# Expert gates spread over partitions by DMA through DRAM in fp32 instead of by selection matmuls and copies

## What was changed

The gate matrix stays fp32. Its tile is laid out expert-major, one fp32 transpose turns it to 128 rows (16 experts times 8 token tiles), ScalarE copies it, and SyncE stores the 64 KB to a DRAM tensor `moe_rows` (`gates_out`). From there broadcasting DMAs (`gates_in`) write each half (512 tokens) of all eight pairs to SBUF, each row repeated to 64 partitions: 128 partitions x 8 x 512 fp32, 2 MB for each half and b, in a part for two pairs and one for six. Their room is that of tiles that are free by then: the keys `ks` of the causal attention and its `probs`. The `gates` matmuls, their copies, the bf16 splits of gates and of b2, the `sel` constant and three of the 22 steps of the top-2 chain go; the bias product in `joined` is one fp32 matmul instead of three bf16 ones. `weigh` waits for its part of the load. The step lists of all engines are laid out anew, over the whole kernel; the list of SyncE also holds the stores and loads of the attention behind (`c0.stack`, `c0.fetch`), among which the gate loads of b = 1 stand.

```diff
--- before.py
+++ after.py
@@ -862,24 +862,24 @@
                  max_total=plan.before[-1], pv_done=pv_done, pv_total=STEPS * NB)
-def moe_phase(nc, ctx, mem, banks, misc, norm, H, item, io, h_ready, banks_free, gates_free):
+def moe_phase(nc, ctx, mem, banks, misc, norm, H, item, io, h_ready, banks_free, ws):
     E = 16
-    ENDS, PAIRS, NTOP = 32, 16, 22
-
-    zb, yb, wb = banks[:, 0:2, :], banks[:, 2:4, :], banks[:, 6, :]
+    ENDS, PAIRS, NTOP = 32, 16, 19
+
+    zb, yb = banks[:, 0:2, :], banks[:, 2:4, :]
     short = misc.bank
     mo = short[:, 0:4 * C].rearrange("p (i c) -> p i c", i=4)
     w1f, w1r, w1p, b1, w2 = mem["w1f"], mem["w1r"], mem["w1p"], mem["b1"], mem["w2"]
-    b2f, b2r, b2p = mem["b2f"], mem["b2r"], mem["b2p"]
+    b2 = mem["b2"]
     gwf, gwr, gwp, gb, rev = mem["gwf"], mem["gwr"], mem["gwp"], mem["gb"], mem["rev"]
-    sel, ii, gamma, beta, identb = mem["sel"], mem["ii"], mem["gamma"], mem["beta"], mem["identb"]
+    ii, gamma, beta, ident, identb = mem["ii"], mem["gamma"], mem["beta"], mem["ident"], mem["identb"]
     logit, logit2, hit, tmp = mem["logit"], mem["logit2"], mem["hit"], mem["tmp"]
-    gate, top, gparts, gt = mem["gate"], mem["top"], mem["gparts"], mem["gt"]
-    hs, ws, yw, yt = mem["hs"], mem["ws"], mem["yw"], mem["yt"]
+    gate, top, gt = mem["gate"], mem["top"], mem["gt"]
+    hs, yw, yt = mem["hs"], mem["yw"], mem["yt"]
     y, ysq, ystat = mem["y"], mem["ysq"], mem["ystat"]
     def sem(n):
@@ -890,14 +890,18 @@
         return p - p // 8
     s_const, s_w1, s_w2 = sem("const"), sem("w1_loaded"), sem("w2_loaded")
-    w_split, w1_split, w_ready = sem("w_split"), sem("w1_split"), sem("w_ready")
+    w_split, w1_split = sem("w_split"), sem("w1_split")
     logit_ready, top_step, exp_ready = sem("logit_ready"), sem("top_step"), sem("exp_ready")
     gt_ready, gt_kept = sem("gt_ready"), sem("gt_kept")
-    z_ready, relu_done, yb_ready, w_kept = sem("z_ready"), sem("relu_done"), sem("yb_ready"), sem("w_kept")
+    z_ready, relu_done, yb_ready = sem("z_ready"), sem("relu_done"), sem("yb_ready")
+    gates_stored = sem("gates_stored")
+    gates_loaded = [[[sem(f"gates_loaded{i}_{half}_{part}") for part in range(2)] for half in range(2)] for i in range(NB)]
+    rows = nc.dram_tensor("moe_rows", [NB, E, T], F32, kind="Internal").ap()
+    PARTS = (slice(0, 2), slice(2, 8))
     yw_done, pair_added = sem("yw_done"), sem("pair_added")
     mo_ready, y_done, h_done = sem("mo_ready"), sem("y_done"), sem("h_done")
     y_step, yrstd_done, yn = sem("y_step"), sem("yrstd_done"), sem("yn")
-    small = ((gwf, "gw"), (b2f, "b2"), (gb, "gb"), (rev, "rev"), (b1, "b1"), (ii, "ii"), (gamma, "gamma"),
+    small = ((gwf, "gw"), (b2, "b2"), (gb, "gb"), (rev, "rev"), (b1, "b1"), (ii, "ii"), (gamma, "gamma"),
              (beta, "beta"))
     NCONST = 16 * len(small)
@@ -909,7 +913,22 @@
                     sp.dma_start(dst[:], io[key]).then_inc(s_const, 16)
                 sp.dma_start(w1f[:], io["w1"]).then_inc(s_w1, 16)
                 sp.dma_start(w2[:], io["w2"]).then_inc(s_w2, 16)
-                sp.dma_start(sel[:], io["sel"]).then_inc(s_w2, 16)
+            elif what == "gates_out":
+                sp.wait_ge(gt_kept, b + 1)
+                sp.dma_start(rows[b].rearrange("e (t q) -> (e t) q", t=NT), gt[b][:]).then_inc(gates_stored, 16)
+            elif what == "gates_in":
+
+                half, part = arg
+                sp.wait_ge(gates_stored, 16 * (b + 1))
+                for done in ws[b][half][1]:
+                    sp.wait_ge(*done)
+                if b and half:
+                    sp.wait_ge(yw_done, PAIRS)
+                pairs = rows[b, :, 512 * half:512 * half + 512].rearrange("(j k) q -> k j q", k=2)
+                for k in range(2):
+                    one = pairs[k:k + 1, PARTS[part]]
+                    sp.dma_start(ws[b][half][0][64 * k:64 * k + 64, PARTS[part]],
+                                 one.broadcast_to([64, one.shape[1], 512])).then_inc(gates_loaded[b][half][part], 16)
         return step
     def gpsimd(pool):
@@ -957,8 +976,7 @@
                 a.activation(top[:, 5, :], top[:, 4, :], ACT.Exp).then_inc(exp_ready, 1)
             elif what == "gt":
                 a.wait_ge(gt_ready, b + 1)
-                a.activation(gt[b][:], short[:].bitcast(BF16)[:, 0:512].rearrange("p (t q) -> p t q", t=4),
-                             ACT.Copy).then_inc(gt_kept, 1)
+                a.activation(gt[b][:], short[:, 0:P], ACT.Copy).then_inc(gt_kept, 1)
             elif what == "relu":
                 s, n = arg, b * ENDS + arg
                 if n == 0:
@@ -968,13 +986,6 @@
                     a.wait_ge(yb_ready, b * PAIRS + (s // 2 - 1))
                 a.activation(hs[:, s % 4, :], zb[:, s % 2, :], ACT.Relu, bias=b1[:, s % E:s % E + 1])\
                  .then_inc(relu_done, 1)
-            elif what == "gates":
-
-                m = b * PAIRS + arg
-                a.wait_ge(w_ready, m + 1)
-                if m >= 2:
-                    a.wait_ge(yw_done, m - 1)
-                a.activation(ws[:, arg % 2, :], wb, ACT.Copy).then_inc(w_kept, 1)
         return step
     def tensor(pe):
@@ -982,7 +993,7 @@
             n = b * PAIRS + p
             if n == 0:
-                pe.wait_ge(s_w2, 32)
+                pe.wait_ge(s_w2, 16)
             pe.wait_ge(relu_done, b * ENDS + (2 * p + 2))
             if n >= 2:
                 pe.wait_ge(yw_done, n - 1)
@@ -1009,21 +1020,17 @@
             elif what == "gt":
                 pe.wait_ge(top_step, NTOP * (b + 1))
                 misc.take(pe)
-                for t in range(4):
-                    r = pe.transpose(short[:].bitcast(BF16)[:, P * t:P * t + P],
-                                     gparts[:, t].rearrange("p h c -> p (h c)"), identb[:])
+                r = pe.transpose(short[:, 0:P], gate[:].rearrange("p e t -> p (e t)"), ident[:])
                 r.then_inc(gt_ready, 1)
                 misc.free = (gt_kept, b + 1)
             elif what in ("joined0", "joined1"):
                 half = int(what[-1])
                 pe.wait_ge(pair_added, 14 * b + 7 * half + 7)
-                if b == 0 and half == 0:
-                    pe.wait_ge(w_split, 12)
+                pe.wait_ge(gt_kept, b + 1)
                 misc.take(pe)
                 for i in range(4):
-                    for k in range(3):
-                        pe.matmul(mo[:, i, :], gt[b][:, i, :], b2p[:, k, half, :], start=(k == 0), stop=False)
+                    pe.matmul(mo[:, i, :], gt[b][:], b2[:, 4 * half + i, :], start=True, stop=False)
                     r = pe.matmul(mo[:, i, :], yt[:, half, P * i:P * i + P], ii[:], start=False, stop=True)
                 r.then_inc(mo_ready, 1)
                 misc.free = (y_done, 2 * b + half + 1)
@@ -1041,18 +1048,6 @@
                                   x[b][:, 4 * half:4 * half + 4, :].rearrange("p t q -> p (t q)"),
                                   start=(k == 0), stop=(k == 2))
                 r.then_inc(z_ready, 1)
-            elif what == "gates":
-                half, e = arg // 8, 2 * arg % E
-                if arg == 0:
-                    pe.wait_ge(gt_kept, b + 1)
-                    if b == 0:
-                        pe.wait_ge(s_w2, 32)
-                        for free in gates_free:
-                            pe.wait_ge(*free)
-                if b or arg:
-                    pe.wait_ge(w_kept, b * PAIRS + arg)
-                pe.matmul(wb, sel[:, half, e // 2, :], gt[b][:].rearrange("p t q -> p (t q)"),
-                          start=True, stop=True).then_inc(w_ready, 1)
             elif what == "second":
                 second(b, arg)
         return step
@@ -1081,9 +1076,6 @@
                 dve.wait_ge(logit_ready, b + 1)
             else:
                 dve.wait_ge(top_step, NTOP * b + stage)
-            gv = [gparts[:, :, :, E * k:E * k + E].rearrange("p t h e -> p h t e") for k in range(3)]
-            g4 = gate[:].rearrange("p (h t) e -> p h t e", h=2)
-            t4 = tmp[:].rearrange("p (h t) e -> p h t e", h=2)
             if stage == 0:
                 r = dve.tensor_tensor(logit[:], short[:, 0:NT * E].rearrange("p (t e) -> p t e", t=NT),
                                       gb[:].unsqueeze(1).broadcast_to([P, NT, E]), ALU.add)
@@ -1107,36 +1099,26 @@
                 r = dve.tensor_tensor(hit[0][:], hit[0][:], e16(top[:, 6, :]), ALU.mult)
             elif stage == 17:
                 r = dve.tensor_tensor(hit[1][:], hit[1][:], e16(top[:, 7, :]), ALU.mult)
-            elif stage == 18:
-                r = dve.tensor_tensor(gate[:], hit[0][:], hit[1][:], ALU.add)
-            elif stage == 19:
+            else:
                 if b:
                     dve.wait_ge(gt_ready, b)
-                else:
-                    dve.wait_ge(w_split, 7)
-                for h in range(2):
-                    r = dve.tensor_copy(gv[0][:, h], g4[:, h])
-            elif stage == 20:
```

(115 more changed lines are left out.)

267 lines of the change are left out of this document (133 added, 134 removed).

## The program it belongs to

```python
h = tok(x, L0_tok_W)
h = h + causal_attention(_layernorm(h))          # 8 heads of 8, called a0/a1 below
h = h + experts(_layernorm(h))                   # m0/m1
h = h + attention(_layernorm(h))                 # 4 heads of 16, c0/c1
h = h + slice_attention(_layernorm(h))           # s0/s1

def experts(x, gate_w, gate_b, w1, b1, w2, b2, gamma, beta):
    gate_logits = x @ gate_w + gate_b
    topk_vals, topk_idx = jax.lax.top_k(gate_logits, 2)
    topk_w = jax.nn.softmax(topk_vals, axis=-1)
    h = jax.nn.relu(jnp.einsum('bsh,ehf->bsef', x, w1) + b1)
    expert_out = jnp.einsum('bsef,efh->bseh', h, w2) + b2
    sel = jnp.take_along_axis(expert_out, topk_idx[:, :, :, None], axis=2)
    moe = jnp.sum(topk_w[..., None] * sel, axis=2)
    y = x + moe
    return (y - mean(y)) / jnp.sqrt(var(y) + 1e-5) * gamma + beta
```

## The kernel as it stood

| | before |
|---|---|
| median of 3 runs | 472.96 us (471.7 to 474.69) |
| span of the profiled execution, slowest core (5) | 487.3 us |
| spans of cores 0 to 7 in it | 468.9, 473.0, 468.0, 474.7, 484.9, 487.3, 469.8, 467.4 us |
| busy, share of span on core 5 | PE 463.4 us (95%), DVE 342.6 (70%), ACT 279.5 (57%), POOL 147.3 (30%) |
| mean granted TensorE clock of cores 0 to 7 | 0.996, 0.986, 0.996, 0.992, 0.932, 0.933, 0.992, 1.000 |
| DMA | 21.64 MB, mean 44 GB/s |

### One profiled run, no edit

How to read it: one execution, slowest core, us unless ns; L and a number is a source line. 1 busy time by engine, 2 the same in 40 slices (tenths; PEclk the granted TensorE clock), 3 DMA queues, 4 the chain that set the end, 5 groups by cost and what they waited for, 6 DMA issues and landing times.

```text
span 487.3 us, 7924 instructions; the slowest of 8 cores (467.4 to 487.3 us)
## 1 busy us (share of the span) xinstructions
PE 463.4 (95%) x2880; PEld 197.5 (41%) x2880; DVE 342.6 (70%) x768; ACT 279.5 (57%) x547; POOL 147.3 (30%) x147
## 2 busy tenths in 40 slices
...
DMA packets 17705, 21.64 MB, mean 44 GB/s; under 512 B 7331, under 2 KB 15179, under 8 KB 17026
## 3 DMA queue, kind: packets, MB, share of 16 engines
...
## 4 chain that ended last, share of the span: by engine, by line
PE 73%; DVE 12%; DMA 4%; ACT 4%; issue 2%; POOL 2%; SPq 2%; ACTq 0%; POOLq 0%; DVEq 0%
PE banks L651 13%; PE banks L670 12%; PE banks L622 12%; DVE attn_mxp L762 7%; PE banks L1040 6%; PE banks L990 4%; PE banks L254 3%; DMA attn_ks<-attn_stack 3%; ACT attn_probs L555 2%; PE banks L1487 2%; PE banks L1387 2%; PE banks L673 2%; PE banks L1507 1%; PE banks L625 1%; SPq L489 1%
## 5 line engine op out<-in xcount | busy, mean ns | idle before, releaser
L762 DVE TENSOR_REDUCE attn_mxp<-banks 128x1 f32<-128x512 f32 (+3 forms) x320 | 179.6, 604 | 32.4 <-PE banks L622 17.0
L555 ACT ACTIVATE attn_probs<-banks 128x512 f32<-128x512 f32 (+3 forms) x320 | 153.1, 542 | 76.4 <-PE banks L673 29.6
L622 PE MATMUL banks<-attn_ks,attn_qs 99*128 99x512 bf16 (+4 forms) x320 | 108.9, 378 | 6.8 <-DVE attn_mxp L762 2.8
L670 PE MATMUL banks<-attn_qs,attn_ks 99*128 99x512 bf16 (+4 forms) x320 | 102.9, 369 | 1.5 <-ACT attn_probs L555 1.1
L73 POOL TENSOR_TENSOR norm_stat<-norm_stat,norm_mhalf 128x4 f32<-128x4 f32 x16 | 16.9, 1059 | 214.0 <-DVE norm_stat L67 213.9
L651 PE MATMUL banks<-attn_probs,attn_v 128*32 128x512 f32 (+3 forms) x640 | 79.0, 578 | 0.1
L622 PEld LDWEIGHTS banks<-attn_ks,attn_qs 128*128 128x128 bf16 (+1 forms) x320 | 31.8, 103 | 65.1 <-DVE attn_mxp L762 42.3
L969 ACT ACTIVATE moe_hs<-banks,moe_b 128x512 f32<-128x512 f32 x64 | 43.1, 690 | 24.8 <-PE banks L1040 21.7
L670 PEld LDWEIGHTS banks<-attn_qs,attn_ks 128*128 128x128 bf16 (+1 forms) x320 | 30.7, 101 | 60.7 <-ACT attn_probs L555 42.7
L1040 PE MATMUL banks<-norm_xt,moe_w1p 128*128 128x512 bf16 x192 | 49.5, 380 | 0.2 <-ACT moe_hs L969 0.2
L923 POOL TENSOR_TENSOR moe_yt<-moe_yt,moe_yw 128x512 f32<-128x512 f32 x28 | 35.9, 1284 | 34.9 <-DVE moe_yw L1139 33.9
...
## 6 DMA issues: line engine op xcount, KB each, us to landing
tok_x<-tok_x_dram SPq DMA_DIRECT2D x2, 1152.0 KB, 11.9
attn_stack<-attn_parts SPq DMA_DIRECT2D x11, 192.0 KB, 2.8
...
attn_qs<-attn_stack SPq DMA_DIRECT2D x6, 192.0 KB, 4.5
attn_ks<-attn_stack SPq DMA_DIRECT2D x6, 192.0 KB, 4.7
```

What stands on the lines that cost most here:

```text
L555: act_e.activation(probs[:, GH * slot + j, 0:w], scores_t[:, n % SCORES, 0:w], ACT.Exp, scale=SCALE).then_inc(exp_done, 1)
L622: r = pe.matmul(out[:, 0:w], qs[b][0:K, qt // QT, hh // PACK, P * (qt % QT):P * (qt % QT) + P], ks[b][0:K, kh, hh, 0:w], start=True, stop= ...
L670: r = pe.matmul(into, ks[b][0:K, kt // 4, h0 + j, P * (kt % 4):P * (kt % 4) + P], qs[b][0:K, qh, (h0 + j) // PACK, q0 - 512 * qh:512], sta ...
L762: dve.tensor_reduce(mxp[:, k % 4, j, qt % QT, kh:kh + 1], banks[:, plan.bank[n], 0:w], AX.X, ALU.max)\
```

## On the chip

The kernel now needs 3.8% more time.

The kernel became slower: 492.27 us (median of 4 runs, 490.16 to 492.36) against 473.49 us for the kernel before (4 runs, 471.7 to 474.69); the ratio is 1.0384, 95% interval 1.0356 to 1.0411.

A forecast was written before the change was run, and what follows sets the result against it. TensorE, busy 95% of the experts' stretch, was taken to set the pace: 472.96 - 7.0 - 1.5 + 1.0 = 465.5 us, and another 1.5 us from the new step order gave 464 us, range 457.5 to 470.5 us.

The forecast's parts named there:

- 32 selection matmuls off TensorE's queue give 7.0 us: In the experts: each removed matmul of 512 columns holds TensorE for about 0.22 us, so 32 save 7.0 us.
- the fp32 bias product: In the joining of the experts: one fp32 matmul for three bf16 ones of 64 columns, counted as no gain or loss.
- the sum: Whole kernel: 472.96 - 7.0 - 1.5 + 1.0 = 465.5 us, before another 1.5 us for the new order of steps.
- TensorE sets the pace, so what leaves its queue leaves the time: In the experts: TensorE is busy 95% of the span, and other engines' work mostly fits beside it.
- Relus that come earlier, as ScalarE is free of its copies, give back 1.5 us of TensorE's small holes: In the experts: ScalarE loses 32 copies, 19 us in all; earlier relus return perhaps 1.5 us to TensorE.
- Later loads have eight pairs of room; 1 us of new waits: In the experts: gate loads after the first part have over 20 us of room; new waits cost 1 us.
- the way to the other side: Gate loads delay a weigh or the key fetch, two waits of 10 us; 478 us; slower by over 1%: 0.06.
- The new order of steps gives another 1.5 us: Step lists of the kernel: the new order may give 1.5 us more, taking 465.5 us to 464 us.

## Review

### Why the prediction was wrong

The main cause of the measured outcome: in the experts TensorE did 5.5 us less matmul work, but it stood idle 9.3 us longer (13.3 against 4.0 us) and ran for 8.0 us' worth at the lower clock behind the holes (0.0 before); that stretch went from 116.5 to 128.4 us. The two largest holes stand where TensorE waits for VectorE's layer norm of the next attention (2.9 us) and for the next attention's key fetch (2.8 to 4.7 us). Ahead of the experts 3.5 us were lost and behind them 1.1 us. With matmuls that nobody reads put into the two largest holes, the clock stayed full on six of eight cores and the stretch fell to 121.1 us, which shows that the 8 us are the price of the holes and not of other work. The new step lists carry a large part of this by themselves: with the selection matmuls put back and no gate load at all, the median span of a core was still 14.5 us above the kernel before, some 11 us if waits of the put-back steps are taken off. (Here and below, core spans leave out cores whose mean granted clock was below 0.94.)

Point by point:

- *32 selection matmuls off TensorE's queue give 7.0 us.* The mechanism was right. The matmul work fell by 5.5 us, from 112.7 to 107.2 us; the kernel with the new step lists and the selection matmuls put back has 113.2 us. The rest of the 7.0 is the fp32 bias product, which the sum took as nothing either way: with it one step of 128 tokens in the joining of the experts takes 0.44 us instead of 0.34, start to start, some 1.7 us for the 16 of them, and 7.0 less 1.7 is 5.3.
- *TensorE sets the pace, so what leaves its queue leaves the time.* This is the step that failed. TensorE was 95% busy over the span, but VectorE was close behind it in the second half of the experts (52.7 of 56 us on core 2 from 250 us on, in the kernel before), and the layer norms of the next attention are a chain of its own that TensorE has to wait for. With TensorE ready for the turn of the next attention's input at 41.1 us from the experts' start, the input came at 44.0 us; the turn had been at 43.5 us before. Three VectorE steps of that chain, 0.42 us each before, took 1.49, 1.38 and 1.27 us, each beside an addition of 1.3 to 1.4 us on GpSimd, 2.9 us more in all. The Trainium skill, page "SBUF — State Buffer", section "SBUF: two separate sides", says that VectorE operations with two SBUF inputs and GpSimd operations that read SBUF take a shared port pair in turn, for a whole instruction; this trace agrees, 0.9 to 1.1 us for each. No run took the additions out of the way, so that this overlap makes the whole hole is argued from the sizes and not shown.
- *Relus that come earlier, as ScalarE is free of its copies, give back 1.5 us of TensorE's small holes.* There was less to give: in the experts TensorE had waited 0.7 us for relus, and it waited 1.5 us for them after (core 2). ScalarE, free of its 32 copies, waited 42.3 us for `first` instead of 21.7.
- *Later loads have eight pairs of room; 1 us of new waits.* Half right. The size of the load was well judged (1.5 MB landed 14 to 20 us after issue), the room was not: the second part of the first half has only two pairs ahead of it. VectorE waited 1.9 us for it on core 2 and 5.7 us on core 0, where it landed after 19.0 us and left TensorE a hole of 2.7 us. With the step lists of before, in which the gates are turned later, ScalarE's copy to the landed gates took 24 us and TensorE stood 11.3 us. And the prediction named the late key fetch only as the way to the other side: it took 8.9 us with a 1.5 MB gate load issued 0.4 us behind it, against 4.7 to 5.7 us for the first half's fetch before, a hole of 4.1 us. With a quarter of the gate traffic the core span fell by 5 us (485.9 to 480.9), so three quarters of the traffic are worth under a third of the 17 us.
- *The new order of steps gives another 1.5 us.* Wrong, and the largest miss. The four combinations, in core spans: old lists with selection matmuls 469, new lists with selection matmuls 483.5, new lists with loads 485.9, old lists with loads 498.2 us. The new lists cost 14.5 us without a single gate load, but with my placing of the selection matmuls, which waited 3.6 us for ScalarE's copies; less that, some 11 us is an estimate of the lists' own price. The loads without the new lists cost 29. Neither is ahead of the old kernel.
- *Not in the sum: the granted clock.* The kernel before had a full clock in this stretch (0.0 us lost, median), so nothing in its rows put a price on a hole. After the hole of 2.9 us it averaged 0.66 for 5 us, after that of 4.1 us it was 0.50 for some 8 us, and there four matmuls of `second` took 1.98 us instead of 1.08. The Trainium skill, page "TensorE: Matmul & The Clock Gate", section "What's actually happening", has two states, 1.2 GHz when idle and 2.4 GHz when busy; the granted clock here agrees, 0.50 and 1.00.

The 3.5 us ahead of the experts come from the new lists too: with the old lists and the gate loads, that stretch took 188.3 us against 189.4 before, and with the new lists and no gate load 191.7 to 195.1 us. The trace shows one likely cause at the start. Two fills of the attention's value tiles on VectorE, 1.76 us each, ran at 1.23 and 3.37 us before, where VectorE had nothing else; the new list puts them at 29.10 and 31.24 us, ahead of the split of the queries. The chain of waits after:

```profile
29.10 1.76 DVE attn_v L793
31.24 1.76 DVE attn_v L793
...
35.75 1.46 DVE attn_parts L517
37.26 1.48 PE banks L708 x9
```

TensorE stood 2.66 us before L708 and was busy 2.35 of the 6 us from 34 to 40, and from 42 to 52 us it ran at 0.50 (core 2), where the kernel before had 1.00:

```profile
42.00:47.00 5.00, 4.47 (x27) 2.97 (x27) 3.76 (x12) 0.00 (x0) 0.00 (x0) 0.50 0.44 124
```

That this move alone makes the 3.5 us was not tried. Open stays as well how the 14.5 us of the lists divide between single moves, and why transfers on cores 4 to 7 were slower in one execution when the last load stood ahead of the fetch.
